# Three mixture-of-experts stages run each token through its two chosen experts only, by way of rows in DRAM

### Which function is being tuned?

```python
# x: (2048, 256); w_gate: (256, 8); wi_0, wi_1: (8, 256, hid); wo: (8, hid, 256)
h = layernorm(x)
logits = h @ w_gate
best, which = top_k(logits, 2)            # two experts of each token
share = softmax(best)
for each expert e:
    y_e = (silu(h @ wi_0[e]) * (h @ wi_1[e])) @ wo[e]
x = x + tanh(g) * (share[0] * y_which[0] + share[1] * y_which[1])
```

### What does the change do?

All three stages are rewritten around a buffer `expert_rows` of 19456 rows of 256 numbers in DRAM, with room for 2048 rows of each expert. ScalarE's queue fills it with zeros once, while layer 0's cross-attention runs. A stage then has three parts, one after another.

First, routing for all 16 tiles: layernorm, logits and two best as before, one tile at a time; a small matmul with a triangular matrix counts, for every token, how many before it chose the same expert, which gives it a row number; GpSimd writes the tile's normalised rows to those rows with two indirect DMAs per tile (`scatter`).

Second, a loop over 39 tiles of 128 sorted rows (4096 rows fill at most 39 tiles when each expert's last tile is padded). A small table in SBUF holds each tile's first row and expert. SyncE and TensorE read them into registers (`value_load`); SyncE loads the 128 rows, TensorE turns them round, multiplies them standing by the expert's weights moving (addressed by register), turns the hidden values round and multiplies them by the output weights; the result goes back over the same rows.

Third, two indirect DMAs per token tile bring the two result rows of each token back (`gather`), and VectorE adds them to `x` with their shares.

The core of the diff, with its indentation reduced; all the old body of `moe_part` goes, and `...` marks what is left out:

```diff
+SLOT_CAP = BATCH * SEQ
+SLOT_TILES = 2 * BATCH * SEQ // P + EXPERTS - 1
+FILL = 2048
+FILL_ROWS = P * FILL // DIM
+SLOT_ROWS = -(-((EXPERTS - 1) * SLOT_CAP + SLOT_TILES * P) // FILL_ROWS) * FILL_ROWS
+expert_rows = nc.dram_tensor("expert_rows", (SLOT_ROWS, DIM), F32).ap()
+fills = SLOT_ROWS // FILL_ROWS
...
+def fill_rows(queue):
+    rows = expert_rows.rearrange("(p n) d -> p (n d)", p=P)
+    for c in range(fills):
+        queue.dma_start(rows[:, c * FILL:(c + 1) * FILL], attn_w[:, 8192:8192 + FILL]).then_inc(zero_fill, 16)
...
+def chunks_of(hid):
+    n = -(-hid // P)
+    return n, hid // n
...
+sp.wait_ge(zero_fill, 16 * fills)
+sp.wait_ge(sem(sc_s), since(sc_s, 32 * TILES))
+sp.wait_ge(sem(table_s), since(table_s, 9))
+rows = {}
+def load_tile(j):
+    rows[j] = sp.value_load(row_i[0:1, j:j + 1], min_val=0, max_val=SLOT_ROWS - P)
+    sp.dma_start(x_in[:, j % 4, :], expert_rows[bass.ds(rows[j], P), :]).then_inc(sem(x_loaded[j % 4]), 16)
+def store_tile(j):
+    sp.wait_ge(sem(y_s), since(y_s, j + 1))
+    sp.dma_start(expert_rows[bass.ds(rows.pop(j), P), :], y_out[:, j % 4, :]).then_inc(sem(y_stored[j % 4]), 16)
+for j in range(4):
+    load_tile(j)
+for j in range(NT):
+    if j + 4 < NT:
+        sp.wait_ge(sem(in_turned), since(in_turned, j + 1))
+        load_tile(j + 4)
+    if j >= 2:
+        store_tile(j - 2)
+store_tile(NT - 2)
+store_tile(NT - 1)
...
+def rank(i):
+    pe.wait_ge(sem(pm_s), at(pm_s, i, 1))
+    if i == 0:
+        pe.wait_ge(sem(acc_zero), since(acc_zero, 1))
+    else:
+        pe.wait_ge(sem(acc_s), at(acc_s, i, 0))
+    if i >= 2:
+        pe.wait_ge(sem(prod_s), at(prod_s, i, -1))
+    pe.matmul(bank_s[i % 2][:, 0:EXPERTS], earlier[:, :], pm_r[:, i, :], start=True, stop=False)
+    pe.matmul(bank_s[i % 2][:, 0:EXPERTS], ones[:, :], acc_r[:, i, :], start=False, stop=True)\
+        .then_inc(sem(rank_s), 1)
+for i in range(-3, TILES):
+    if 0 <= i + 2 < TILES:
+        logits(i + 2)
+    if 0 <= i:
+        rank(i)
+    if i + 3 < TILES:
+        turn(i + 3)
+pe.wait_ge(sem(acc_s), at(acc_s, TILES, 0))
+pe.matmul(bank_o[:, 0:EXPERTS], ones[:, :], acc_r[:, TILES, :], start=True, stop=True).then_inc(sem(counts_s), 1)
...
+def turn_in(j):
+    pe.wait_ge(sem(x_loaded[j % 4]), since(x_loaded[j % 4], 16 * (j // 4 + 1)))
+    if j >= 2:
+        pe.wait_ge(sem(inT_s), since(inT_s, j - 1))
+    for k in range(KC):
+        mm = pe.transpose(bank_t[j % 2][:, k * P:(k + 1) * P], x_in[:, j % 4, k * P:(k + 1) * P], ident[:, :])
+    mm.then_inc(sem(in_turned), 1)
+def gate_up(j):
+    pe.wait_ge(sem(inT_s), since(inT_s, j + 1))
+    if j >= 2:
+        pe.wait_ge(sem(hid_s), since(hid_s, j - 1))
+    for k in range(KC):
+        mm = pe.matmul(bank_p[j % 2][:, 0:2 * hid], x_inT[:, j % 2, k, :],
+                       ffn_w[:, bass.ds(experts[j] * (2 * hid) + k * EXPERTS * 2 * hid, 2 * hid)],
+                       start=(k == 0), stop=(k == KC - 1))
+    mm.then_inc(sem(gu_s), 1)
+def turn_hidden(j):
+    pe.wait_ge(sem(hid_s), since(hid_s, j + 1))
+    if j >= 2:
+        pe.wait_ge(sem(hidT_s), since(hidT_s, j - 1))
+    for c in range(n_down):
+        mm = pe.transpose(bank_s[j % 2][0:rows_down, c * P:(c + 1) * P],
+                          hid_b[:, j % 2, c * rows_down:(c + 1) * rows_down], ident[:, :])
+    mm.then_inc(sem(hid_turned), 1)
+def down(j):
+    pe.wait_ge(sem(hidT_s), since(hidT_s, j + 1))
+    if j >= 2:
+        pe.wait_ge(sem(y_s), since(y_s, j - 1))
+    e = experts.pop(j)
+    for c in range(n_down):
+        mm = pe.matmul(banks_y[j % 2][:, 0:DIM], hidT_b[0:rows_down, j % 2, c, :],
+                       ffn_w[0:rows_down, bass.ds(e * DIM + (wd_at + c * EXPERTS * DIM), DIM)],
+                       start=(c == 0), stop=(c == n_down - 1))
+    mm.then_inc(sem(down_s), 1)
+pe.wait_ge(sem(table_s), since(table_s, 9))
+experts[0] = pe.value_load(expert_i[0:1, 0:1], min_val=0, max_val=EXPERTS - 1)
+turn_in(0)
+for j in range(NT + 2):
+    if j + 1 < NT:
+        turn_in(j + 1)
+    if j < NT:
+        gate_up(j)
+    if j + 1 < NT:
+        experts[j + 1] = pe.value_load(expert_i[0:1, j + 1:j + 2], min_val=0, max_val=EXPERTS - 1)
+    if 1 <= j <= NT:
+        turn_hidden(j - 1)
+    if j >= 2:
+        down(j - 2)
...
+def copy_in(j):
+    act.wait_ge(sem(in_turned), since(in_turned, j + 1))
+    if j >= 2:
+        act.wait_ge(sem(gu_s), since(gu_s, j - 1))
+    act.activation(x_inT[:, j % 2, :, :], bank_t[j % 2][:, 0:DIM].rearrange("p (k t) -> p k t", k=KC), ACT.Copy)\
+        .then_inc(sem(inT_s), 1)
+def gate_tanh(j):
+    act.wait_ge(sem(gu_s), since(gu_s, j + 1))
+    if j >= 2:
+        act.wait_ge(sem(hid_s), since(hid_s, j - 1))
+    act.activation(th_b[:, j % 2, 0:hid], bank_p[j % 2][:, 0:hid], ACT.Tanh, scale=0.5).then_inc(sem(tanh_s), 1)
+def copy_y(j):
+    act.wait_ge(sem(down_s), since(down_s, j + 1))
+    if j >= 4:
+        act.wait_ge(sem(y_stored[j % 4]), since(y_stored[j % 4], 16 * (j // 4)))
+    act.activation(y_out[:, j % 4, :], banks_y[j % 2][:, 0:DIM], ACT.Copy).then_inc(sem(y_s), 1)
...
+def inverse_spread(i):
+    pool.wait_ge(sem(aggr), at(aggr, i, 1))
+    pool.tensor_tensor(var_r[:, i:i + 1], mv_r[:, i, 1:2], ln_eps[:, :], ALU.add).then_inc(sem(var), 1)
+    pool.wait_ge(sem(var), at(var, i, 1))
+    pool.tensor_tensor(rstd_r[:, i:i + 1], var_r[:, i:i + 1], minus_half[:, 0:1], ALU.pow)\
+        .then_inc(sem(rstd), 1)
+def best_as_float(i):
+    pool.wait_ge(sem(mi_s), at(mi_s, i, 1))
+    pool.tensor_copy(topf_r[:, i, :], topi_r[:, i, 0:2]).then_inc(sem(tf_s), 1)
+def count_picks(i):
+    pool.wait_ge(sem(pk_s), at(pk_s, i, 1))
+    pool.tensor_tensor(pm_r[:, i, :], pick_r[:, i, 0, :], pick_r[:, i, 1, :], ALU.add).then_inc(sem(pm_s), 1)
+    pool.wait_ge(sem(pm_s), at(pm_s, i, 1))
+    if i == 0:
+        pool.wait_ge(sem(acc_zero), since(acc_zero, 1))
+    else:
+        pool.wait_ge(sem(acc_s), at(acc_s, i, 0))
+    pool.tensor_tensor(acc_r[:, i + 1, :], acc_r[:, i, :], pm_r[:, i, :], ALU.add).then_inc(sem(acc_s), 1)
+def scatter(i):
+    pool.wait_ge(sem(slot_s), at(slot_s, i, 1))
+    for n in range(2):
+        pool.indirect_dma_start(
+            out=expert_rows, out_offset=bass.IndirectOffsetOnAxis(ap=slots[:, i, n:n + 1], axis=0),
+            in_=xn_r[:, i, :], in_offset=None).then_inc(sem(sc_s), 16)
+pool.wait_ge(zero_fill, 16 * fills)
+for i in range(-3, TILES + 1):
+    if i + 3 < TILES:
+        inverse_spread(i + 3)
+    if 0 <= i + 1 < TILES:
+        best_as_float(i + 1)
+    if 0 <= i < TILES:
+        count_picks(i)
+    if 1 <= i:
+        scatter(i - 1)
+def gather(i):
...
+pool.wait_ge(sem(hidT_s), since(hidT_s, NT))
+for b in range(4):
+    pool.wait_ge(sem(y_stored[b]), since(y_stored[b], 16 * len(range(b, NT, 4))))
+for i in range(TILES):
+    gather(i)
...
+def find_slots(i):
+    dve.wait_ge(sem(rank_s), at(rank_s, i, 1))
+    dve.tensor_tensor(prod_r[:, i, :, :], pick_r[:, i, :, :],
+                      bank_s[i % 2][:, 0:EXPERTS].unsqueeze(1).broadcast_to([P, 2, EXPERTS]), ALU.mult)\
+        .then_inc(sem(prod_s), 1)
+    dve.wait_ge(sem(prod_s), at(prod_s, i, 1))
+    with nc.allow_low_precision(reason="row numbers are whole"):
+        dve.tensor_reduce(slots[:, i, :], prod_r[:, i, :, :], AX, ALU.add).then_inc(sem(slot_s), 1)
+for i in range(-3, TILES + 1):
+    if i + 3 < TILES:
+        norm_stats(i + 3)
+    if 0 <= i + 1 < TILES:
+        two_best_of(i + 1)
+    if i + 3 < TILES:
+        norm_apply(i + 3)
+    if 0 <= i < TILES:
+        pick(i)
+    if 1 <= i:
+        find_slots(i - 1)
...
+step(dve.tensor_tensor(above, bank_o[:, 0:EXPERTS].unsqueeze(2).broadcast_to([P, EXPERTS, TILES]),
+                       tile_starts[:, :, :], ALU.is_gt))
+dve.wait_ge(sem(table_s), since(table_s, 1))
+step(dve.tensor_reduce(n_tiles, above, AX, ALU.add))
+dve.wait_ge(sem(table_s), since(table_s, 2))
+step(dve.tensor_tensor_scan(ends, ones[:, 0:EXPERTS], n_tiles, 0.0, ALU.mult, ALU.add))
+step(dve.tensor_scalar(gain, n_tiles, -float(P), float(SLOT_CAP), ALU.mult, ALU.add))
+dve.wait_ge(sem(table_s), since(table_s, 4))
+step(dve.tensor_tensor(past, ends[:, 0:EXPERTS - 1].unsqueeze(1).broadcast_to([P, NT, EXPERTS - 1]),
+                       tile_ids[:, :].unsqueeze(2).broadcast_to([P, NT, EXPERTS - 1]), ALU.is_le))
+dve.wait_ge(sem(table_s), since(table_s, 5))
+step(dve.tensor_tensor(past_rows, past, gain[:, 0:EXPERTS - 1].unsqueeze(1)
+                       .broadcast_to([P, NT, EXPERTS - 1]), ALU.mult))
+with nc.allow_low_precision(reason="expert numbers are whole"):
+    step(dve.tensor_reduce(expert_i, past, AX, ALU.add))
+dve.wait_ge(sem(table_s), since(table_s, 7))
+step(dve.tensor_reduce(skip_f, past_rows, AX, ALU.add))
+dve.wait_ge(sem(table_s), since(table_s, 8))
+step(dve.scalar_tensor_tensor(row_i, tile_ids[:, :], float(P), skip_f, ALU.mult, ALU.add))
+step(dve.tensor_tensor(leads_r, top_r[:, :, 0], top_r[:, :, 1], ALU.subtract))
...
+def copy_hidden(j):
```

(166 more changed lines are left out.)

140 lines of the change are left out of this document (56 added, 84 removed).

### What did one profiled run look like?

How to read it: one execution, slowest core, us unless ns; L and a number is a source line. 1 busy time by engine, 2 the same in 40 slices (tenths; PEclk the granted TensorE clock), 3 DMA queues, 4 the chain that set the end, 5 groups by cost and what they waited for, 6 DMA issues and landing times. The chain is left out here.

```text
span 2498.1 us, 36181 instructions
## 1 busy us (share of the span) xinstructions
PE 2232.7 (89%) x12183; PEld 1455.8 (58%) x12183; DVE 1478.3 (59%) x3144; ACT 620.1 (25%) x1206; POOL 473.3 (19%) x570
## 2 busy tenths in 40 slices
PE   4888799979999999899999687788999999999986
PEld 2555456546666666544444354445656568999975
DVE  3888756556666666444443689884544445555554
ACT  1333311133333333210110243431111112222211
POOL 3666300023333333100000243340000000000000
PEclk9888799989999999999999789888999999999996
DMA  4000020030000000000000300002000000000001
GB/s 112 5 3 4 27 76 0 0 75 7 6 6 6 6 6 5 18 1 0 0 0 0 106 4 3 4 2 87 0 1 0 0 1 14 9 9 9 9 5 34
DMA packets 65524, 41.52 MB, mean 17 GB/s; under 512 B 21035, under 2 KB 64181, under 8 KB 64693
## 3 DMA queue, kind: packets, MB, share of 16 engines
q1 hardware_dynamic: 62960, 40.31, 5.6%
q10 hardware_dynamic: 2500, 0.40, 0.2%
HBM read 38.60 MB, written 2.10 MB: 16 GB/s over the span
## 5 line engine op out<-in xcount | busy, mean ns | idle before, releaser
L428 PE MATMUL bank_p<-qk_all,ffn_w 128*128 128x512 f32 (+1 forms) x576 | 267.6, 609 | 0.0
L428 PE MATMUL bank_s<-qk_all,ffn_w 128*128 128x512 f32 (+1 forms) x576 | 259.0, 592 | 0.0
L1391 PE MATMUL bank_s<-qk_all,o_all 128*64 128x512 f32 x384 | 148.0, 910 | 61.1 <-DVE E L1641 38.6
L428 PEld LDWEIGHTS bank_p<-qk_all,ffn_w 128*128 128x128 f32 (+1 forms) x576 | 109.8, 193 | 126.5 <-issue 125.1
L439 PE MATMUL bank_o<-ffn_w,E 128*128 128x256 f32 (+2 forms) x640 | 176.0, 400 | 1.3 <-DVE x L533 1.3
L439 PE MATMUL bank_y<-ffn_w,E 128*128 128x256 f32 (+2 forms) x640 | 175.9, 400 | 0.0
L428 PEld LDWEIGHTS bank_s<-qk_all,ffn_w 128*128 128x128 f32 (+1 forms) x576 | 107.9, 187 | 114.9 <-issue 111.9
L493 DVE SCALAR_TENSOR_TENSOR PT<-PT,bank_p 128x512 f32<-128x512 f32 (+1 forms) x72 | 49.5, 687 | 203.4 <-ACT PT L472 203.4
L439 PEld LDWEIGHTS bank_o<-ffn_w,E 128*128 128x128 f32 (+2 forms) x640 | 110.7, 189 | 90.5 <-issue 80.8
L335 POOL TENSOR_TENSOR o_all<-o_all,ln_eps 128x4 f32<-128x4 f32 x16 | 3.2, 199 | 729.9 <-DVE o_all L329 729.9
L439 PEld LDWEIGHTS bank_y<-ffn_w,E 128*128 128x128 f32 (+2 forms) x640 | 111.1, 189 | 52.1 <-issue 42.4
(11 more groups left out here) (273 smaller groups left out, 4153.6 us busy)
## 6 DMA issues: line engine op xcount, KB each, us to landing
c_tok<-in_ctx_dram SPq DMA_DIRECT2D x64, 64.0 KB, 1.8
attn_w<-in_L_xattn_Wq_dram SPq DMA_DIRECT2D x2, 2048.0 KB, 8.0
attn_w<-in_L_xattn_Wo_dram SPq DMA_DIRECT2D x2, 2048.0 KB, 15.4
ffn_w<-in_L_ffn_wi_dram SPq DMA_DIRECT2D x4, 512.0 KB, 6.2
c_even<-in_ctx_dram SPq DMA_DIRECT2D x32, 64.0 KB, 2.3
c_odd<-in_ctx_dram SPq DMA_DIRECT2D x32, 64.0 KB, 2.3
ffn_w<-in_L_ffn_Wg_dram SPq DMA_DIRECT2D x4, 512.0 KB, 6.5
ffn_w<-in_L_ffn_Wu_dram SPq DMA_DIRECT2D x4, 512.0 KB, 7.3
```

Of the source, the lines that this page charges most:

```text
L428: mm = pe.matmul(b[0:rows, :], wgu[k][:, off + a * rows:off + (a + 1) * rows], xT_g[:, k, :], start=(k == 0), stop=(k == KC - 1))
L1391: mm = pe.matmul(bank_s[g % 2][rows, :], qkT_n[:, f, rows], kb[:, f, b, h0:h0 + 8, :], start=True, stop=True)
```

### What were the times without the change?

| what | before |
|---|---|
| time, median of 3 runs (lowest to highest) | 2507.86 us (2503.21 to 2508.62) |
| span of the profiled execution | 2498.1 us |
| PE (matmul) busy | 2232.7 us, 89% |
| DVE busy | 1478.3 us, 59% |
| ACT busy | 620.1 us, 25% |
| POOL busy | 473.3 us, 19% |
| DMA moved | 41.52 MB |

### What was expected?

TensorE was taken to bound the three old stages, 907 us; new loops 455, routing and gathering 420 and zero fill 3 made 878 us, about 30 us less of 2507.9: 2475 us predicted, between 2370 and 2600.

### Faster or slower?

Change in run time: -7.3%.

The kernel takes 2319.74 us (median of 4 runs, 2317.40 to 2324.03) against 2506.33 us before: a ratio of 0.9266 with a 95% interval from 0.9249 to 0.9283, so about 187 us less. I had forecast 2475 us and a range down to 2370 us.

A forecast was written before the change was run, and what follows sets the result against it.

The forecast's parts named there:

- the price of a sorted tile: Loops over 39 sorted tiles: TensorE 2.4, about 3.6 and 4.15 us a tile by hidden size, about 455 us with register costs.
- 0.5 us a tile for register reads, waits and addresses: Loops over sorted tiles: a guessed 0.5 us added to each tile's matmul time.
- Each transposed block counted as two instructions: TensorE in the sorted loops: a transposed 128 block priced at 0.16 us, twice per float32 matmul.
- Prices taken as busy time over count: TensorE in the sorted loops: 0.16 us a transposed block, 0.24 us for 256 columns, 0.47 us for 512.
- The price of routing: Routing before each loop: 4.5 us a tile, 80 us, plus 15 us for last landing, table and first tile.
- The gathering: After each loop: 32 indirect DMA issues at an assumed 1.1 us of GpSimd, 35 us, plus 10 us of ends.
- The zero fill: Filling the DRAM rows, 20 MB: may delay the first stage by a few us, 3 us in the sum.
- The stages before: The three old expert stages: 189, 354 and 364 us, 907 us in all, TensorE busy for 878 us.
- The way to the other side: Register reads stopping TensorE about 1 us a tile, or indirect DMAs of 1.6 us: about 2590 us; slower had chance 0.38.

### Why the gain was several times the forecast

The forecast was about 30 us less, most of the matmul time saved being given back; the kernel took 187 us less.

**The main cause of the gain: most of the experts' matmul work left TensorE, which bounded the stages before and still paces their loops.** The three stages went from 888.8 to 670.4 us, and TensorE's busy time in them from 878 to 413 us. The loops over sorted tiles take 294 us in all, at 1.63, 2.49 and 3.02 us a tile, in the steady state with no gap between matmuls. That TensorE paces them is shown by the kernel that computes gate and up twice: it took 2469.61 us, 149.9 us more, and the tile's period grew by just the streamed time of the added instructions (0.86 us in layer 0, 1.72 us in layer 2). The mechanism was forecast: matmul work goes, and part of it is given back in routing and gathering that nothing hides. The sizes were wrong: 595 us went (888.8 less 294) and 376 us came back, where I had put 452 (907 less 455) and 420.

**The step that failed was the price of a sorted tile.** I had put 2.4, 3.6 and 4.15 us of TensorE and 0.5 us of register reads and waits, 455 us in all, and the loops took 294 us. Three terms make up the 161 us:

- 0.5 us a tile for register reads, waits and addresses, 58 us: there is no such cost. With the experts' weights at fixed addresses and no register read on TensorE, the kernel took 2320.81 us against 2319.74 us, and the period stayed at 1.63 us. The trace of the change records the reads, 117 `TENSOR_LOAD` instructions of TensorE of 0.30 to 0.53 us, 44.7 us in all; one runs from 441.40 to 441.70 us, where matmuls follow each other without a gap. So the reads take time, but beside the matmuls. The Trainium skill, page "DMA: Bandwidth & Descriptors", section "Latency and other measured facts", gives a floor of about 0.6 us for a `tensor_load`. If TensorE stood still that long in each of 117 tiles, it would lose an estimated 70 us by that figure. The records above are shorter than that floor, and the run with fixed addresses shows no such loss. The Trainium skill's page "TensorE: Matmul & The Clock Gate" says in the table at its head that TensorE's queue holds 64 instructions. That fits a sequencer that reads while queued matmuls run, but no run here shows the queue's depth.
- Each transposed block counted as two instructions, 69 us (11 blocks over the three layers, at 0.16 us, 39 times): the loop's rows have two instructions for two blocks, and four for two float32 matmuls. A count in the trace before would have told it: layer 1's cross-attention turns one block for each of 16 query and 16 key heads in each of 16 tiles, which makes 512, and it shows 512 instructions.
- Prices taken as busy time over count, 0.16, 0.24 and 0.47 us: each burst of matmuls ends with a tail that the next one overlaps, so this counts the tail for every burst. From start to start, the instructions take 0.11, 0.216 and 0.43 us. That is 50 us over the loops; the ramps at their beginning and end, which I had left out, and layer 0's waits for rows take some 16 us back.

**The price of routing was near, and it is GpSimd's.** I had put 95 us a stage, of which 80 us for 16 tiles at 4.5 us and 15 us for the last landing, the table and the first tile; it was 80 us in all. The pace was right at 4.54 us a tile, in part by luck: two DMAs at 1.1 us were in it, and leaving one out saves 1.24 us a tile (each takes 1.0 us, and 0.3 us pass to the next), so the rest had been put too high. Without one of the two the stages' routing took 61 us and the kernel 2262.81 us, so the issues are on the path. The extra 15 us were right as well: 11.4 us pass before the first scatter and 4.5 us behind the last. What was too dear is the product. 16 tiles at 4.5 us are 72 us and not 80, and they took 64.4 us, because the last four, with no normalising of later tiles beside them, go at 2.6 to 3.1 us. Over three stages I was 45 us too high here.

**The gathering came out by luck.** I had put 45 us, as 35 us for 32 issues and 10 us of ends. The issues take 40 us, 1.25 us from one to the next where I had assumed 1.1, and the ends 6 us. Over three stages the sum was 2 us too low (137 us against 135).

**The zero fill was under-priced.** I had allowed a few microseconds; the first expert stage began 32 us late. ScalarE's queue is held for 25.7 us by 19 DMAs of 1 MB in a row, in the opening block, which every engine must end before the first cross-attention begins, and the first context load waits another 5 us behind them. With one fill in each tile of the cross-attention the kernel took 2292.92 us, 27 us less, for the same bytes. What stays, 3.6 us, comes mostly from the opening block, where GpSimd now makes more constants (they end at 20.8 us, and ended at 17.2 us; the first transposition is at 23.5 us, and was at 20.3 us).

**The stages before were read too wide.** I took 907 us for them from stretches with round bounds; cut at their first and last instruction they are 888.8 us. This error worked the other way by 18 us.

These terms and the 5 us of layer 1's cross-attention close the sum: 161 and 45 us too dear, against 18, 29, 2 and 5 us too cheap, make 152 us, and 29 us of forecast gain with them 181 us, where the spans show 180.

**The way to the other side fell whole.** It needed a register read that stops TensorE for a microsecond a tile, or an indirect DMA of 1.6 us and more. The first costs nothing, and the second takes 1.3 us with its gap.

**The gain is not spread evenly.** Routing and gathering cost 125 to 126 us in every stage, and nothing hides them. Layer 0 (hidden size 128) goes from 188.7 to 196.4 us, layer 1 from 348.1 to 226.5 us, layer 2 from 352.0 to 247.4 us. With the old code put back in layer 0, and the new one kept in layers 1 and 2, the kernel took 2307.53 us, 12 us less than with the change in all three: there the change is a loss.

### What carries over to other kernels?

Price a sparse form of a stage as fixed cost plus slope: here 126 us to sort and gather 2048 rows, against a loop that costs just the matmuls that stay; it pays in layer 2 (352 us dense) and not in layer 0 (189 us dense). Take an instruction's cost from start to start in a full stream, and its number from what a known loop in the trace has, before multiplying it by hundreds. Put bulk transfers that nobody waits for between the tiles of a running stage and not ahead of it, in a block that everything waits for. (This and the old code in layer 0 were measured one at a time, 27 and 12 us; together they were not run.)

### What did the runs show of the hardware?

- Matmuls whose moving operand is addressed by a register stream as fast as those with a fixed address: 0.216 us for 256 columns in both.
- An indirect DMA of 128 rows of 1 KB takes GpSimd 0.95 us as a gather and 1.0 us as a scatter, 0.3 us pass to the next, and it lands 2.4 us (scatter) or 2.8 us (gather) after issue. The prediction had assumed 1.1 us.
- During the 19 fills the DMA engines were full (the last columns of the view by stretch are the granted clock, their busy share and GB/s), and the queue that issued them was held for 1.35 us a DMA (25.7 us by 19). From 20 to 46 us nearly nothing else ran:

```profile
20.00:46.00 26.00, 0.00 (x0) 0.00 (x0) 0.80 (x3) 0.00 (x0) 1.50 (x5) 1.00 1.01 418
```

- A gathering part with TensorE idle is paid for in the next block too. Two things add up to 4.6 of the 5.3 us that layer 1's cross-attention lost. First, the hand-over from block to block is longer: VectorE's first instruction there comes 2.41 us after the last addition, where it was 0.32 us, as its rows in the timelines of the kernel after and of before show:

```profile
537.88 0.16 DVE L1497 TENSOR_TENSOR gcol<-gcol 128x1 f32<-128x1 f32 x1 [2.41 <-PEq L463]
```

```profile
495.70 0.16 DVE L1247 TENSOR_TENSOR gcol<-gcol 128x1 f32<-128x1 f32 x1 [0.32 <-PEq L413]
```

  Why it is longer was not taken apart. Second, TensorE comes from a granted clock of 0.55 in the gathering, and the same four instructions take 2.07 us at first and 1.03 us a little later (its timeline in the kernel after); until then it loses some 2.5 us (from VectorE's first instruction to the last row below 7.2 us pass, and 4.7 us to its counterpart in the kernel before, the row behind it):

```profile
539.49 2.07 PE L906 MATMUL bank_p<-attn_w,qn 128*128 128x256 f32 x4
...
541.78 1.92 PE L906 MATMUL bank_o<-attn_w,qn 128*128 128x256 f32 x4
...
545.09 1.03 PE L906 MATMUL bank_o<-attn_w,qn 128*128 128x256 f32 x4
```

```profile
500.42 1.03 PE L656 MATMUL bank_o<-attn_w,qn 128*128 128x256 f32 x4
```

  With the dense stage ahead of it, the part from the end of layer 0's stage to the beginning of layer 1's took 539.6 us again and not 544.8 us (539.4 us before). In the traces of the four other kernels with a gathering ahead of it, it took 542.6 to 544.6 us. The corresponding parts behind layers 1 and 2 lost little as a whole, though the hand-over is 2.4 and 2.3 us there too: they take 316.1 and 447.9 us, and took 315.7 and 447.5 us.
